# Four orders of TensorE's work in an attention loop, in place of two

### What does this kernel compute?

```python
# x: 4096 x 256, 16 heads of 16
qkv = x @ W_attn + b_attn
q, k, v = jnp.split(qkv, 3, axis=-1)          # then to (heads, T, 16)
att = jnp.einsum('bhtd,bhsd->bhts', q, k) / jnp.sqrt(D)
att = att + _alibi_causal_mask(T, H, x.dtype)[None]
att = jax.nn.softmax(att, axis=-1)
y = jnp.einsum('bhts,bhsd->bhtd', att, v)
...
x = _layernorm(x + y @ W_proj + b_proj)
x = _layernorm(x + _L0_ffn_ref(x, ...))       # gated layer, two 1024 x 1024 layers, down
```

### What does the change do?

`PLACES` gives four lists in place of two: five, three, five and three ring entries in the steps of a group of four, where there were four in each. TensorE's loop gets an order for each of the four. Weighted sums stand once in the first step, once in the second, twice in the third (for the step two back and the step one back) and not in the fourth. ScalarE copies a finished tile's sums ahead of its third exponential of the second step, where it did so after the fourth.

```diff
-    PLACES = ((1, 1, 2), (1, 2, 1))
+    PLACES = ((2, 1, 2), (1, 2), (1, 1, 1, 1, 1), (1, 1, 1))
...
-        for count in PLACES[n % 2]:
+        for count in PLACES[n % 4]:
...
-                due, first, second, third = ring_at[n]
+                due, at = ring_at[n][0], ring_at[n][1:]
...
-                score(n, 0)
-                if n % 2 == 0:
-                    maxima(first)
+                if n % 4 == 0:
+                    maxima(at[0])
+                    score(n, 0)
+                    maxima(at[1])
                     score(n, 1)
-                    maxima(second)
-                    score(n, 2)
-                    if n >= LAG:
-                        weigh(n - LAG)
-                    score(n, 3)
-                    maxima(third)
-                else:
-                    score(n, 1)
-                    maxima(first)
                     if n >= LAG:
                         weigh(n - LAG)
                     score(n, 2)
-                    maxima(second)
+                    maxima(at[2])
                     score(n, 3)
-                    maxima(third)
+                elif n % 4 == 1:
+                    score(n, 0)
+                    maxima(at[0])
+                    if n >= LAG:
+                        weigh(n - LAG)
+                    score(n, 1)
+                    maxima(at[1])
+                    score(n, 2)
+                    score(n, 3)
+                elif n % 4 == 2:
+                    maxima(at[0])
+                    weigh(n - LAG)
+                    score(n, 0)
+                    maxima(at[1])
+                    score(n, 1)
+                    maxima(at[2])
+                    score(n, 2)
+                    maxima(at[3])
+                    weigh(n - LAG + 1)
+                    maxima(at[4])
+                    score(n, 3)
+                else:
+                    score(n, 0)
+                    maxima(at[0])
+                    score(n, 1)
+                    maxima(at[1])
+                    score(n, 2)
+                    maxima(at[2])
+                    score(n, 3)
...
                 for j in range(4):
                     e = 4 * n + j
+                    if (s, j) == (LAG - 1, 2) and n >= LAG:
+                        take_sums(NT * g + tb - 1)
                     act.wait_ge(scores_ready, e + 1)
                     nc.scalar.activation(probs[:, e % PSLOTS, 0:TB - skip], psum[:, bank[e], 0:TB - skip],
                                          ACT.Exp).then_inc(exp_done, 1)
-                if s == LAG - 1 and n >= LAG:
-                    take_sums(NT * g + tb - 1)
```

### What does the profiler show before the change?

The page is one execution under the profiler, slowest core; times in us unless marked ns, Lnnn a source line. Parts: engine busy times, 40 slices in busy tenths (PEclk is TensorE's granted clock), DMA queues, the critical chain, the costliest instruction groups (busy, mean ns, idle before and its releaser), DMA issues. The chain is left out here.

```text
span 2316.6 us, 36676 instructions
## 1 busy us (share of the span) xinstructions
PE 2248.9 (97%) x13794; PEld 1254.0 (54%) x13794; DVE 1712.9 (74%) x2851; ACT 1450.9 (63%) x2849; POOL 232.2 (10%) x382
## 2 busy tenths in 40 slices
PE   6999999999999999999999999997999999999998
PEld 3444444444444444444444444423888888888886
DVE  3878999998899998999998899962543643643642
ACT  3337888777788786788877788885343443443442
POOL 4441000101000001100011100010000000000000
PEclk9999999998999998999998999998999999999999
DMA  7753000018100012010014000033000100100000
GB/s 220 242 174 86 13 13 13 19 29 254 39 20 20 23 30 63 20 38 20 3 46 149 38 6 6 6 96 114 28 10 27 36 9 27 36 9 27 9 10 10
DMA packets 72866, 118.03 MB, mean 51 GB/s; under 512 B 11744, under 2 KB 37088, under 8 KB 72496
## 3 DMA queue, kind: packets, MB, share of 16 engines
q1 hardware_dynamic: 63232, 102.68, 14.3%
q10 hardware_dynamic: 7440, 12.85, 1.7%
q0 software_dynamic: 2048, 0.56, 0.1%
HBM read 79.84 MB, written 48.30 MB: 55 GB/s over the span
## 5 line engine op out<-in xcount | busy, mean ns | idle before, releaser
L602 DVE TENSOR_REDUCE chunk_max<-psum 128x1 f32<-128x512 f32 (+3 forms) x2176 | 1312.4, 668 | 167.9 <-PE psum L415 88.5
L568 ACT ACTIVATE probs<-psum 128x512 f32<-128x512 f32 (+3 forms) x2304 | 1114.6, 593 | 298.3 <-PE psum L437 292.6
L437 PE MATMUL psum<-Qs,Ks 54*128 54x512 f32 (+3 forms) x2304 | 826.2, 449 | 3.3 <-ACT w_early L532 1.4
L412 PE MATMUL psum<-Ks,Qs 52*128 52x512 f32 (+3 forms) x2304 | 755.5, 423 | 6.2 <-DVE chunk_max L602 3.1
L437 PEld LDWEIGHTS psum<-Qs,Ks 54*128 54x128 f32 x2304 | 379.9, 189 | 586.6 <-ACT probs L568 542.6
L457 PE MATMUL y_psum<-probs,Vs 128*32 128x512 f32 (+3 forms) x4608 | 588.2, 583 | 12.1 <-POOL probs L658 10.3
L412 PEld LDWEIGHTS psum<-Ks,Qs 52*128 52x128 f32 x2304 | 375.8, 189 | 75.4 <-DVE chunk_max L602 56.1
L922 PE MATMUL hid_psum<-hid_hi,Ks 128*128 128x512 f32 x1024 | 406.5, 397 | 0.0
L922 PE MATMUL hid_psum<-hid_lo,Ks 128*128 128x512 f32 x1024 | 404.6, 395 | 0.0
L1105 DVE TENSOR_TENSOR hid_lo<-full_f,hid_hi 128x512 fp32r<-128x512 f32 x192 | 134.9, 703 | 270.7 <-ACT hid_hi L1002 269.7
L1000 ACT ACTIVATE full_f<-hid_psum,scales 128x512 f32<-128x512 f32 x128 | 88.2, 689 | 311.6 <-PE hid_psum L922 287.1
(11 more groups left out here) (99 smaller groups left out, 1127.4 us busy)
## 6 DMA issues: line engine op xcount, KB each, us to landing
parts_dram<-w_early SPq DMA_DIRECT2D x32, 512.0 KB, 3.8
Ks<-parts_dram SPq DMA_DIRECT2D x192, 64.0 KB, 2.7
Qs<-parts_dram SPq DMA_DIRECT2D x144, 64.0 KB
yT_dram<-acc ACTq DMA_DIRECT2D x32, 256.0 KB, 2.6
Ks<-ffn_w_copy_dram SPq DMA_DIRECT2D x16, 512.0 KB, 11.8
Vs<-v_ones_dram SPq DMA_DIRECT2D x24, 256.0 KB, 2.9
yT<-yT_dram SPq DMA_DIRECT2D x32, 128.0 KB
sums<-yT_dram SPq DMA_DIRECT2D x32, 128.0 KB
```

The costliest lines, as they stand in the source:

```text
L412: mm = nc.tensor.matmul(psum[:, r % RINGS, at:at + w], Qs[rows, tb, slot, u * P:(u + 1) * P], Ks[rows, g % 2, c, slot, 0:w], start=True, s ...
L437: nc.tensor.matmul(psum[:, bank[e], 0:TB - skip], Ks[rows, g % 2, s // SUB, slot, (s % SUB) * P:(s % SUB + 1) * P], Qs[rows, tb, slot, ski ...
L568: nc.scalar.activation(probs[:, e % PSLOTS, 0:TB - skip], psum[:, bank[e], 0:TB - skip], ACT.Exp).then_inc(exp_done, 1)
L602: nc.vector.reduce_max(chunk_max[:, tb, half, slots[0]:slots[-1] + 1, u, c], psum[:, r % RINGS].rearrange("p (s k) -> p s k", s=len(slots) ...
```

### What were the times without the change?

| what | value |
|---|---|
| median of three runs | 2312.13 us (2310.38 to 2312.17) |
| profiled execution: its time, its span | 2318.3 us, 2316.6 us |
| granted clock of TensorE, mean | 0.975 |
| TensorE matmul busy | 2248.9 us (97%) |
| TensorE weight load busy | 1254.0 us (54%) |
| VectorE busy | 1712.9 us (74%) |
| ScalarE busy | 1450.9 us (63%) |
| GpSimd busy | 232.2 us (10%) |
| reductions of ring entries (L602) | 2176, 1312.4 us |
| exponentials (L568) | 2304, 1114.6 us |
| matmuls of scores (L437) | 2304, 826.2 us |
| matmuls of ring entries (L412) | 2304, 755.5 us |
| matmuls of weighted sums (L457) | 4608, 588.2 us |

### What happened to the run time?

New time over old: 1.0345, so slower.

The kernel became slower: 2391.25 us (2390.18 to 2399.68, four runs) against 2312.15 us (2310.38 to 2318.62), a ratio of 1.0345 with a 95% interval of 1.0314 to 1.0376. That is 79 us. The profiled execution took 2391.2 us, with a span of 2389.4 us, at a mean granted clock of 0.98 (before 0.975), so the clock isn't the reason.

A forecast was written before the change was run, and what follows sets the result against it. VectorE was taken as full far from the diagonal, waiting for TensorE elsewhere: some 7 us gained there, less 3 us for the copy and 1 us or nothing for the mask, net about -4 us, so 2308 us, range 2293 to 2327.

The forecast's parts named there:

- The step that failed: Attention far from the diagonal: pairs of a score and a maximum in opposite halves stay as many; no change expected there.
- A second step: Far from the diagonal: VectorE, busy 19.93 of 20.00 us, leaves no order of TensorE's work that shortens that stretch.
- The order's own gain: Attention, four steps: about 9.81 us, 0.17 us less; 24 us at most over 144 groups, some 7 us expected.
- The copy's wait: TensorE's wait for ScalarE's copy of finished sums should double from 7.9 us in 26 tiles, costing +3 us.
- The mask's wait: The third step's second weighted sum waits for GpSimd's mask once a tile: 1 us more or nothing.
- The slower side: Long section empties or fills score and maxima banks, losing 0.1 us per four steps; with copy's wait 2326 us; chance 0.32.

### Why was the prediction wrong?

**The main cause.** The change made the kernel 79 us slower because its ring entries (the scores made the other way round, whose maxima VectorE takes) came to stand beside scores of the same half of TensorE's rows. Neighbours in the same half don't overlap, and so a group of four steps takes four places more, 475 in all (a place is the time of one matmul, or of two that run side by side in different halves). With the halves of the ring entries swapped, and nothing else, the changed kernel took 2295.35 us in place of 2391.25, and the kernel before, given the same swap, went from 2313.74 us to 2395.11. So the wrong halves cost 81 us in the old order and 96 us in the new one, and the new order with right halves gains 18 us (2295.35 against 2313.74, a ratio of 0.9911, 0.9886 to 0.9936).

**The step that failed** is the one that said that the pairs of a score and a maximum in opposite halves "stay as many" and that nothing would happen far from the diagonal. I assumed that the ring of maxima goes on beginning each group of four with the lower half, as it did before. Nothing in the plan guarantees that: a step that asks for five entries hits the cap on the lead, gets four, and shifts what follows in its tile by one entry. The profile before couldn't show the new parity; it was to be had by counting through the first steps of the plan with its cap. What a place costs was measured only afterwards: a short section grew from 1.90 to 2.13 us, 0.23 us.

The sum with that term: a group of four steps takes 3 x 2.13 + 4.31 = 10.70 us after, against 3.09 + 1.90 twice, 9.98 us, before. 0.72 us in the 107 groups that begin with the upper half is 77 us; measured are 79. That it comes so close is in part luck, since only 80 of the 107 are full groups of sixteen entries and in the other 27 of the 134 the new order should gain. Counted over the whole program, a place costs less than in the short section: 0.19 us in the new order (96 us for 497 places) and 0.18 us in the old one (81 us for 459).

**A second step failed, with the other sign:** that VectorE, busy 19.93 us of 20, is full far from the diagonal and that no order of TensorE's work shortens that stretch. The changed kernel with the halves swapped needs 9.78 us for four steps there, where the kernel before needs 9.98 us, and VectorE shows busy in both (9.77 us and 9.94 us). The busy time hides short waits. This row from 200 to 1380 us of the kernel before gives the mean length of a reduction, in ns, behind the busy time:

```profile
L602 DVE TENSOR_REDUCE chunk_max<-psum 128x1 f32<-128x512 f32 x1566 | 968.1, 683 | 72.6 <-PE psum L412 51.5 <-PE psum L415 15.4
```

One record is 0.68 us long, but three in a row take 1.89 us in all (in a short section after the change), and the median distance between two starts in this stretch is 0.60 us: each record overlaps the next. Sixteen need an estimated 9.6 us, and so the kernel before left some 0.4 us of VectorE's time unused in each group of 9.98 us, in waits too short to part the records. The pace followed TensorE's order.

**How the loss got past VectorE.** The places that were added soon go beyond those 0.4 us: a group takes 10.70 us, and VectorE waits 0.25 us in a short section. In the kernel before with swapped halves, two places came into two steps, 0.46 us, and these grew by 0.32 us (4.99 to 5.31): the short section by its full 0.23 us, the long one by 0.09. I read this as the long section's wait for ScalarE taking up the rest (a weight load waited 0.39 us for it before); no run shows it by itself.

**The order's own gain** was right in kind. Forecast were 9.81 us for a group of four steps with right halves; with the halves swapped it measured 9.78 us, the long section 4.11 us as in the sum. Only about 7 us of the possible 24 were then let through, because VectorE was taken for full; 18 came through, most of the groups lying in just that stretch.

**The copy's wait** doubled, as forecast (7.9 to 15.6 us in the same stretch). It isn't the loss: with the halves swapped the kernel keeps the copy's new place and a wait of 19.5 us there, and takes 2295.35 us; with the copy alone put back to its old place it took 2506.24 us. **The mask's wait**, forecast at 1 us more or nothing, fell: the weight loads waited 2.8 us for GpSimd from 200 to 1380 us, against 14.2 us before.

**The slower side** named in the prediction (2326 us, scores and maxima banks emptying in the long section) wasn't the way in which it came, and fell short by 65 us. Its sum doesn't quite come out either: 144 groups at 0.1 us and 3 us for the copy, on 2312, are 2329 us.

The Trainium skill, page "TensorE: Matmul & The Clock Gate", Part 3 on packing small matmuls, says that matmuls whose tiles lie in different row groups run concurrently, while matmuls start and end in program order. This case agrees on the first by the 0.23 us that one pair broken up costs. On the order it agrees for the starts: the six start records of the short section after the change (1122.83 to 1123.65 us) stand in the plan's order. Ends are modelled in these traces and can't show it. The program order is the part that matters here: a maximum of the free half that stands one place further back doesn't overtake.

### What carries over to other kernels?

When small matmuls share TensorE by rows, the order in which the halves meet is part of the schedule. Count the pairs of the new order through the program's own plan, caps and first steps included, before weighing anything else. Don't take a busy share near 100% for a bound: where an engine's records overlap, compare the distance of their starts in an unbroken run (0.60 us here) with the mean distance in the stretch (9.98 us for sixteen, 0.62 us). The difference is what another engine's order can still win, and the slack that it can spend before it loses. And where an order is changed together with a helper's place (here the copy), test them apart: one of them may be what makes the other bearable.

### What was not expected of the hardware?

A short wait of TensorE, once in a tile, was dear beyond its length. With the copy late, TensorE's matmuls waited 27.1 us for it in 22 tiles of the stretch from 200 to 1380 us, where they waited 5.8 us with the copy early, yet the kernel lost 115 us. In one of these waits TensorE was busy 0.71 us of 2 us; then the granted clock fell to 0.50, that is 1.2 GHz, at about 677 us. It was at 0.50 in the windows from 678 to 680 and from 704 to 706 us, though TensorE was busy 2.00 us of each 2 us shown.

In the records of the whole trace from 200 to 1570 us, the matmuls stood still for 1.27 to 1.41 us 22 times with the copy late, and 13 times the clock fell within 2.4 us of the stop's beginning; 5 falls came without such a stop. With the copy early no stop there was over 0.9 us, and the clock fell 3 times. So the stops and the falls go together here, but a fall doesn't need a stop, and 9 stops had none. By the rate at which time followed the mean clock among runs of one kernel (1.46 to 1.9 us for each 0.001), an estimated 64 to 84 us of the 115 are the clock. No run of its own separates the two.
